# Stage one of a two-layer kernel: scan inputs ahead of attention, another order inside a tile with the rotation's sums on GpSimd, an interleaved end, row shifts ahead of row loads

## The diff under test

Point by point:

- One half row moves from behind the tiles to the end of tile 0 and one to the start of tile 1, so three are left behind the last tile.
- In a tile the next tile's k is projected later (after the transposes of p), q and v earlier; the rows on GpSimd all come behind the scaling of q and k. The half rows of the scan stand at other places among VectorE's operations.
- The rotation writes the cosine product to a tile in SBUF, and GpSimd adds both products (for q and k at once) ahead of its scaling. VectorE's two sums per tile are gone.
- At the opening the fourth tap of the convolution is a scaled copy on ScalarE, and the B, C and dt row product stands ahead of half the z products.
- At the end the scan's gates are applied to C's row and the last half row early, the output projection starts on the features that are ready, and the last FFN's down product moves behind the first transposes of stage two. The additions of x are on GpSimd.
- SyncE issues the three DMAs that shift x's rows ahead of the waits and loads of the scan's B rows.

```diff
@@ -221,11 +219,11 @@
     return ATT[g - 2] if g >= 2 else None
 
 
-POINTS = [(0, 1, p) for p in "BCD"] + [ATT_AT + (p,) for ATT_AT in ((0, 2), (0, 3), (1, 0), (1, 1), (1, 2)) for p in "ABCD"] \
-    + [(1, 3, p) for p in "ABCDE"] + [("tail", i) for i in range(4)]
+POINTS = [(0, 0, "D")] + [tile + (part,) for tile in ATT[1:] for part in "ABCD"] + [("tail", i) for i in range(3)]
 HALF_AT = {point: j for j, point in enumerate(POINTS)}
 HALVES = 2 * NS
 SLOTS = 4
+LAST_SLOT = 2 * ((HALVES - 1) % SLOTS)
 assert len(POINTS) == HALVES
 
 
...
                     load_next(sp, "keys")
                     FB.emptied(sp, ("k", 1, NT - 1))
                     load_next(sp, "decay_gates")
-                for part in "ABC":
-                    rows_free(sp, (l, t, part))
+                    sp.dma_start(xs[:, 0:2], x_rows[0][:, 0:2]).then_inc(x_again[0], 16)
                 FB.emptied(sp, ("wo", l, t))
                 sp.dma_start(xs[:, t, 0:P], xf[:, t, 0:P]).then_inc(shifted[l][t], 16)
                 sp.dma_start(xs[1:P, t, P:H], xf[0:P - 1, t, P:H]).then_inc(shifted[l][t], 16)
                 before = xf[P - 1:P, t - 1, P:H] if t else zero_row
                 sp.dma_start(xs[0:1, t, P:H], before).then_inc(shifted[l][t], 16)
-                rows_free(sp, (l, t, "D"))
+                for part in "ABCD":
+                    rows_free(sp, (l, t, part))
 
             load_next(sp, "values_gates")
-            FB.filled(sp, ("nT", 1, NT - 2))
-            sp.dma_start(xs[:, 0:NT - 1], x_rows[0][:, 0:NT - 1]).then_inc(x_again, 16)
-            FB.filled(sp, ("nT", 1, NT - 1))
-            sp.dma_start(xs[:, NT - 1], x_rows[0][:, NT - 1]).then_inc(x_again, 16)
-
-            FB.filled(sp, ("down", 1, NT - 1))
+            for i in range(2):
+                FB.filled(sp, ("nT", 1, NT - 2 + i))
+                sp.dma_start(xs[:, NT - 2 + i], x_rows[0][:, NT - 2 + i]).then_inc(x_again[1 + i], 16)
+
+            FB.filled(sp, ("h", 1, NT - 1, HIDDEN_BANKS - 1))
             load_next(sp, "down")
 
     @block.tensor
...
@@ -575,13 +574,13 @@
         def ssm_rows():
             pe.wait_ge(xa_ready, IC)
             loads_done(pe, "ssm_rates")
-            bank = MB.claim(pe, ("BCR",))
+            bank = FB.claim(pe, ("BCR",))
             for c in range(IC):
                 last = mm(bank[0:64 + DTR, :], bcr_w[:, c, :], xa[:, c, :], c == 0, c == IC - 1)
-            close(last, MB)
+            close(last, FB)
 
         def ssm_rates():
-            MB.emptied(pe, ("BCR",))
+            pe.wait_ge(steps_ready, 1)
             for c in range(IC):
                 bank = MB.claim(pe, ("dt", c))
                 close(mm(bank, dt_w[:, c * P:(c + 1) * P], bcr[:, 2, :], True, True), MB)
@@ -601,8 +600,6 @@
             n = (j + 1) // 2
             if n == 0:
                 pe.wait_ge(c_split, 1)
-            if n == 1:
-                MB.emptied(pe, ("z", IC - 1))
             bank = CB.claim(pe, ("Crow", n))
...
@@ -735,9 +735,10 @@
             features(0, t)
         ssm_inputs()
         project(0, 0, "qkv")
-        ssm_project("z", IC)
+        ssm_project("z", IC, range(2))
+        ssm_rows()
+        ssm_project("z", IC, range(2, IC))
         turn_qk(0, 0)
-        ssm_rows()
         for g, (l, t) in enumerate(ATT):
             ahead = ATT[g + 1] if g + 1 < TILES else None
             if g == 0:
@@ -746,41 +747,49 @@
                 features(*ahead)
             scores(l, t)
             if ahead:
-                project(*ahead, "qk")
+                project(*ahead, "q")
             turn_p(l, t, range(2))
+            ssm_row((l, t, "A"))
             if ahead:
                 project(*ahead, "v")
-            ssm_row((l, t, "B"))
             turn_p(l, t, range(2, PAIRS))
-            ssm_row((l, t, "C"))
+            if ahead:
+                project(*ahead, "k")
+            if g == 0:
+                ssm_mean()
             if behind(g):
                 ffn_hidden(*behind(g))
+            ssm_row((l, t, "C"))
             turn_sums(l, t)
-            if g == 0:
-                ssm_mean()
             attend(l, t)
             if behind(g):
                 ffn_down(*behind(g))
             if ahead:
                 turn_qk(*ahead)
+            if g:
+                ffn_in(*ATT[g - 1])
             attend_out(l, t)
             ssm_row((l, t, "D"))
-            if g:
-                ffn_in(*ATT[g - 1])
-        ssm_row((1, 3, "E"))
         ffn_hidden(1, 2)
+        ssm_row(("tail", 0))
+        ffn_down(1, 2)
         ffn_in(1, 3)
-        ssm_row(("tail", 0))
-        ssm_row(("tail", 1))
-        ffn_down(1, 2)
         ffn_hidden(1, 3)
-        ffn_down(1, 3)
-        ssm_row(("tail", 2))
-        ssm_row(("tail", 3))
         loads_done(pe, "ssm_out")
-        pe.wait_ge(gated_ready, IC)
-        for t in range(NT - 2):
-            ssm_out(pe, t)
+        CB.claim(pe, ("out", 0))
+        FB.claim(pe, ("out", 1))
+        for c in range(2):
+            pe.wait_ge(gated_ready, c + 1)
+            for t in range(NT):
+                ssm_out(t, c)
+        pe.wait_ge(last_gated, IC)
+        for t in range(NT):
+            for c in range(2, IC):
+                last = ssm_out(t, c)
+            if t == 1:
+                last.then_inc(out_done, 1)
+        close(last, FB)
+        later_steps["down"] = lambda: ffn_down(1, 3)
 
     @block.scalar
     def _(act):
...
+                bank = MB.filled(act, ("xb", f))
+                run(xb[:, f, CONV - 1:], bank, ACT.Identity, bias=cols["in_b"][:, f:f + 1])
+                free(run(y[:, f, :], bank, ACT.Identity, scale=conv_w[:, f, CONV - 1:CONV], bias=tap_b[:, f:f + 1]), MB)
 
         def conv_silus():
             for f in range(IC):
...
-            for i in range(3):
+            for i in (2, 0, 1):
                 last = run(bcr[:, i, :], bank[32 * i:32 * i + NS, :], ACT.Identity,
                            bias=small_b[32 * i:32 * i + NS, :])
-            free(last, MB)
+                if i == 2:
+                    last.then_inc(steps_ready, 1)
+            free(last, FB)
 
         def rate_exp(c):
             MB.emptied(act, ("dt", c))
...
@@ -887,7 +901,7 @@
             g = l * NT + t
             bank = FB.filled(act, ("qk"[i], l, t))
             if g:
-                act.wait_ge(ssq_ready, g)
+                act.wait_ge(rotated, g)
             run(sq[:, i, :], bank, ACT.Square).then_inc(sq_ready, 1)
 
         def values(l, t):
...
@@ -920,26 +934,25 @@
             ahead = ATT[g + 1] if g + 1 < TILES else None
             if ahead and ahead[0]:
                 features(*ahead)
-            decays((l, t, "A"))
-            for p in range(PAIRS - 1):
+            for p in range(PAIRS):
                 exps(p)
             if ahead:
                 square(*ahead, 0)
-            exps(PAIRS - 1)
+            take(0)
+            take(1)
+            if g == 0:
+                rates()
+            if ahead:
+                values(*ahead)
+            decays((l, t, "A"))
+            take(2)
+            if g:
+                inverse_deviation(*ATT[g - 1])
             if ahead:
                 square(*ahead, 1)
-            if g == 0:
-                rates()
-            take(0)
-            take(1)
+            take(3)
             widen_sums(g)
             decays((l, t, "B"))
-            if ahead:
-                values(*ahead)
-            take(2)
-            take(3)
-            if g:
-                inverse_deviation(*ATT[g - 1])
             if behind(g):
                 ffn_gates(*behind(g))
             tables.hold(ACT.Exp)
@@ -952,11 +965,9 @@
             decays((l, t, "C"))
             if ahead:
                 turned_qk(*ahead)
-            decays((l, t, "D"))
             if g:
                 ffn_features(*ATT[g - 1])
-            if g == 6:
-                stage_two_norms()
+            decays((l, t, "D"))
 
         def widen_sums(g):
 
...
@@ -1022,22 +1034,26 @@
         square(0, 0, 1)
         values(0, 0)
         conv_silus()
+        inverse_norms(0)
+        ssm_rows()
         gate_silus()
         tables.hold(ACT.Exp)
-        inverse_norms(0)
         turned_qk(0, 0)
-        ssm_rows()
         for l, t in ATT:
             attention(l, t)
-        decays((1, 3, "E"))
+        stage_two_norms()
+        ffn_gates(1, 2)
+        tables.hold(ACT.Exp)
+        decays(("tail", 0))
         inverse_deviation(1, 3)
-        ffn_gates(1, 2)
         ffn_features(1, 3)
+        decays(("tail", 1))
+        stage_two_decays(range(LH - UC))
+        ffn_gates(1, 3)
         tables.hold(ACT.Exp)
-        for i in range(3):
-            decays(("tail", i))
-        ffn_gates(1, 3)
-        stage_two_decays()
+        stage_two_steps()
+        FB.emptied(act, ("h", 1, NT - 1, HIDDEN_BANKS - 1))
+        stage_two_decays(range(LH - UC, LH))
 
     @block.vector
     def _(dve):
...
                         in1=y[:, f, :], op0=ALU.mult, op1=ALU.add).then_inc(conv_ready, 1)
+
```

(182 more changed lines are left out.)

102 lines of the change are left out of this document (58 added, 44 removed).

## The program it belongs to

```python
xn = _layernorm(x)
x = x + attn0(xn) + ffn0(xn)      # stage one
xn = _layernorm(x)
x = x + attn1(xn) + ffn1(xn)      # stage two

# attn0, "the scan": 512 features, 16 states, kernel of 4 taps
xb, z = split((normed @ in_w + in_b), 2)
xc = sum(xp[:, k:k + L, :] * conv_w[:, k] for k in range(CONV)) + conv_b
xa = silu(xc)
bc = xa @ bc_w + bc_b
Bm, Cm = bc[..., :N], bc[..., N:]
dt = clip(softplus((xa @ dtr_w + dtr_b) @ dt_w + dt_b), 0.001, 0.1)
a_bar = exp(dt[..., None] * a_diag)
bx = dt_mean * Bm[:, :, None, :] * xa[..., None]
h = a_t * h + bx_t                # for every t and state
y = einsum('bdn,bn->bd', h, c_t)
attn0 = (y * silu(z)) @ out_w + out_b

# ffn0, twice: window attention of 8 heads, then a gated FFN
h = shift_token(x)                # the second half of a row comes from the row before
q, k, v = split(h @ wqkv, 3)
q, k = rotary_xpos(l2norm(q) * qs, l2norm(k) * ksc)
x = x + local_attention(q, k, v) @ wo
h = layernorm(shift_token(x)) @ w1 + b1
a, g = split(h, 2)
x = x + (a * gelu(g)) @ w2 + b2
```

## The kernel as it stood

| what | us |
|---|---|
| time, median of 3 runs (lowest, highest) | 503.59 (502.69, 505.67) |
| time of the profiled execution | 502.58 |
| its span, slowest core | 500.8 |
| spans of cores 0, 1, 4, 5 | 479.6, 478.4, 481.3, 481.0 |
| spans of cores 2, 3, 6, 7 | 500.0, 500.1, 500.8, 500.8 |
| granted TensorE clock, cores 0 and 7 | 0.961, 0.911 of full |
| busy in the span: PE, DVE, ACT, POOL | 442.8, 314.2, 257.6, 223.4 |

### Profiler output for the unedited kernel

The page is one execution under the profiler, slowest core; times in us unless marked ns, Lnnn a source line. Parts: engine busy times, 40 slices in busy tenths (PEclk is TensorE's granted clock), DMA queues, the critical chain, the costliest instruction groups (busy, mean ns, idle before and its releaser), DMA issues.

```text
span 500.8 us, 6532 instructions; the slowest of 8 cores (478.4 to 500.8 us)
## 1 busy us (share of the span) xinstructions
PE 442.8 (88%) x2334; PEld 286.7 (57%) x2334; DVE 314.2 (63%) x528; ACT 257.6 (51%) x586; POOL 223.4 (45%) x129
## 2 busy tenths in 40 slices
PE   1696879679999799999799869999999999999997
PEld 1342325456757475858487647445445445778876
DVE  5393075988999898999887996500569003544231
ACT  2254283567777677787592682323275334353121
POOL 0191002876868688695779472034402001323320
PEclk9997799989999999999988768888887889999999
DMA  6889101110050101031572503000000000000000
GB/s 136 196 224 319 46 1 52 46 31 22 18 154 0 54 0 34 22 63 10 185 184 86 177 0 85 0 1 1 1 0 1 0 0 1 1 1 12 12 1 21
DMA packets 29334, 27.53 MB, mean 55 GB/s; under 512 B 14343, under 2 KB 24150, under 8 KB 29302
## 3 DMA queue, kind: packets, MB, share of 16 engines
q1 hardware_dynamic: 29302, 27.11, 20.2%
HBM read 25.50 MB, written 0.56 MB: 52 GB/s over the span
## 4 chain that ended last, share of the span: by engine, by line
PE 67%; DVE 16%; ACT 8%; issue 5%; DMA 2%; POOL 2%; SPq 0%; DVEq 0%; ACTq 0%; POOLq 0%
PE ps L1632 36%; PE ps L546 25%; DVE one_st L1118 8%; PE ps L555 2%; PE ps L488 2%; DVE one_qk L1048 2%; DVE ps L1048 1%; DVE one_st L1048 1%; ACT one_sm L789 1%; DMA one_xs<-in_L_attn_x 1%; DMA one_xs<-one_xf 1%; ACT L181 1%; PE ps L1640 1%; ACT one_dt L789 1%; DVE one_stat L1054 1%
## 5 line engine op out<-in xcount | busy, mean ns | idle before, releaser
L1369 POOL TENSOR_TENSOR one_y<-one_y,one_st 128x1024 f32<-128x1024 f32 x30 | 70.7, 2358 | 39.6 <-DVE one_st L1048 39.6
L1354 POOL TENSOR_TENSOR one_st<-one_brow,one_xa 128x1024 f32<-128x1024 f32 x32 | 75.2, 2355 | 15.5 <-DMA one_brow<-rows_b 11.6
L1118 DVE TENSOR_TENSOR_SCAN one_st<-ps,one_st 128x512 f32<-128x512 f32 x64 | 74.5, 1204 | 0.0
L789 ACT ACTIVATE ps<-one_dt 128x512 f32<-128x512 f32 x64 | 37.4, 603 | 31.2 <-DVE one_st L1118 31.1
L546 PE MATMUL ps<-one_wqkv,one_hT 128*128 128x512 f32 x96 | 46.1, 618 | 7.6 <-ACT one_sm L789 3.2
L546 PE MATMUL ps<-one_hid,one_w 128*128 128x128 f32 (+1 forms) x384 | 49.0, 286 | 2.6 <-ACT one_vv L789 1.9
L546 PEld LDWEIGHTS ps<-one_hid,one_w 128*128 128x128 f32 (+1 forms) x384 | 45.9, 187 | 5.7 <-ACT one_vv L789 2.9
L1048 DVE TENSOR_TENSOR one_st<-one_st,ps 128x1024 f32<-128x1024 f32 x30 | 36.4, 1215 | 1.9
L1344 POOL TENSOR_TENSOR one_qk<-one_qk,one_rnorm 128x1024 f32<-128x1024 f32 x8 | 15.2, 1902 | 44.7 <-ACT one_rnorm L789 37.4
L546 PE MATMUL ps<-one_w,one_hid 128*128 128x256 f32 (+2 forms) x96 | 29.3, 456 | 5.3 <-DVE one_hid L1259 5.3
L181 ACT ACT_TABLE_LOAD x24 | 30.8, 1283 | 5.8 <-PE ps L1632 4.7
(11 more groups left out here) (216 smaller groups left out, 898.4 us busy)
## 6 DMA issues: line engine op xcount, KB each, us to landing
one_brow<-rows_b SPq DMA_DIRECT2D x16, 256.0 KB, 4.6
one_wqkv<-in_L_ffn_wqkv SPq DMA_DIRECT2D x2, 1536.0 KB, 8.6
one_w<-in_L_ffn_w SPq DMA_DIRECT2D x2, 1364.0 KB
one_w<-in_L_ffn_w SPq DMA_DIRECT2D x2, 640.0 KB
one_in_w<-in_L_attn_in_w SPq DMA_DIRECT2D x1, 1024.0 KB, 8.3
one_wo<-in_L_ffn_wo SPq DMA_DIRECT2D x2, 512.0 KB, 6.3
two_wq<-in_L_attn_Wq SPq DMA_DIRECT2D x1, 1024.0 KB, 5.3
two_w1t<-in_W_turned SPq DMA_DIRECT2D x1, 1024.0 KB, 16.0
```

The source lines that it names most:

```text
L789: return nc.scalar.activation(out, src, func, **kw)
L1118: nc.vector.tensor_tensor_scan(s, decay[:, i % 2, :], s, 0.0, ALU.mult, ALU.add).then_inc(scanned, 1)
L1354: nc.gpsimd.tensor_tensor(st[:, slot:slot + 2, :], row, xa[:, 2 * half:2 * half + 2, :], ALU.mult)\
L1369: nc.gpsimd.tensor_tensor(rows, rows, st[:, slot:slot + 2, :], ALU.add).then_inc(y_added, 1)
```

## Expected

VectorE and TensorE were taken to bind together in the tiles, VectorE's half rows and the last FFN's handovers after them. Savings of 8 - 3.5 + 7 + 5 + 3 = 19.5 us, less 4 for the clock, gave 488 us, range 478 to 500.

## On the chip

The kernel now needs 8.4% less time.

| what | before | after |
|---|---|---|
| time, median (lowest, highest) | 503.63 (502.69, 505.67) | 474.25 (461.18, 489.86) |
| ratio after / before, 95% interval | | 0.9159 [0.909, 0.9228] |
| time of the profiled execution | 502.58 | 462.05 |
| its span, slowest core | 500.8 | 460.3 |
| busy: PE, DVE, ACT, POOL | 442.8, 314.2, 257.6, 223.4 | 410.3, 302.6, 259.9, 243.6 |

The executions of after fall in two groups, 461 to 463 us and 486 to 490 us; in the upper one two or four cores of one die show a lower clock (0.865 to 0.916) than the rest, and the ratio leaves those out. What is to be explained is the step from 503.6 to about 461.6, some 42 us.

A forecast was written before the change was run, and what follows sets the result against it.

The forecast's parts named there:

- I take 4 off, because denser work of TensorE may be met by a lower granted clock.: Whole kernel: 4 us of the 19.5 us saved are given back to a possibly lower granted clock of TensorE.
- Three us in the opening.: Opening: rows product ahead of part of z and one tap off VectorE save 3 of 18.07 us of waiting.
- The seven tiles 8 us faster, tile 1 3.5 slower: Tiles: 1.1 us saved in each of seven, 8 us; one more half row costs tile 1 3.5 us.
- The two VectorE sums of 0.69 us a tile: Tiles: two sums leave VectorE, 1.4 us a tile and 9.7 in seven; 1.1 us a tile counted.
- Two half rows less and 5 us of waits less at the end: End: two half rows leave, 7 us; TensorE's 4.51 us wait and part of the 2.92 us shift wait go, 5 us.
- The way to the other side: Tiles: GpSimd's sum of about 1.9 us in series costs 3 us in each of seven; about 517 us; slower 0.08.

## Looking back

### Why the prediction was wrong: right on the saved work but for its places, wrong on the sign of the clock

The forecast was 488 us (478 to 500): 19.5 us saved, 4 given back by a lower granted clock. The executions with the full clock on all cores took about 461.6, so 42 us were saved.

**The main cause.** Two parts of like size. About 24 us were saved on cores at full clock (core 0: 479.6 to 455.9 us), more than half of it in the opening. About 17 us more came from the clock: before, in the profiled execution, four cores ran some 160 us from the last tile of stage one on at 0.81 of TensorE's full clock (the stretch) and took 500.0 to 500.8 us, some 20 more than the rest; after, none did, and the slowest core took 460.3.

**"I take 4 off, because denser work of TensorE may be met by a lower granted clock."** This is the step that failed, with its sign. TensorE did become denser (on core 0 it was busy for 87% of the span, then for 90%), and the clock rose, from 0.911 to 0.974 on the slowest core. The page before showed the low digits of the clock over thirteen slices of the slowest core, and the view of the cores showed which four had them and what it cost, 21 us. These were rows to be priced as a stake of the change, up or down, and not a margin of 4 us. The stretch became rare, not impossible: in two of the five executions of after two and four cores had a low clock, took 481.5 to 488.1 us, and the time was 486.45 and 489.86 us. That this lies at the forecast is chance: the low clock cost these cores 22 to 36 us beside the others of their execution, and not 4.

What in the change takes the stretch away was narrowed by runs. A kernel with the opening alone has it (492.94 us). With a pause of 5.4 us put into tile 4 or into tile 1 it is still there. With the load of the hidden weights later, the same. With the opening, the half rows and the order in a tile, it's on nearly all cores. With the end added (and the sums still on VectorE) it's gone: 467.0 us, and cores of 456.4 to 467.6. So, as far as these runs show, it hangs on the new end of stage one (the last two of these kernels ran on different chips, but each chip showed the stretch with the old end), which among other things prepares stage two's rates and norms behind the last tile instead of at its start. Which line of that end does it wasn't tried. Where the stretch comes, it sets in 7 to 11 us after TensorE comes back from an idle time of 2.9 to 7.7 us in the last tile, and 3.5 to 7 us after its clock has gone from half to full. But after has such an idle time too, of 3.2 us (240.3 to 243.5 us), and the kernel with the new end and the sums on VectorE has one of 3.6 us (246.0 to 249.6 us), and no stretch follows. Idle time alone is therefore not the whole condition. Its place differs: with the old end it stands ahead of the transposes of p and of a hidden product of 48 matmuls, with the new one behind that product. Whether this matters wasn't tried, and the mechanism stays open.

The Trainium skill, TensorE: Matmul & The Clock Gate, "Part 1: The HAM clock gate", tells of a peak-current limiter that takes the whole die to 13/16 of the clock (1.95 GHz) once a third core of it runs dense matmuls, and holds it while the load lasts. 13/16 is 0.8125, and the trace agrees on this level. It does not agree on the rest: cores 2 and 3 of before were at 0.81 while cores 0 and 1, on the same die, had the full clock in the same work, and the stretch of core 7 ended between 412 and 425 us with TensorE busy for 13.00 of those 13 us. By the page's rule all eight cores would have come out near 500.8 us before, and after near 481.5 to 488.1, which its cores with a low clock took in other executions; the measured spans, 478.4 to 500.8 and 452.7 to 460.3, decide.

**"Three us in the opening."** Under-sized: 12.7 us. I saw that the rows product no longer stood behind all of z, and priced only that. The trace before also shows TensorE idle for 5.75 us until GpSimd had scaled q and k, and behind it, in order, the rows product, stretched to 5.17 us by the half clock of its first part. Taking that product ahead of the transposes of q and k removes a wait, a product's place and its slow clock together: it begins 12.8 us earlier. Done alone, the opening made the kernel 10.7 us faster (492.94 against 503.63) and all of it stayed to the end, so the engines had no slack later to swallow it. The wait for both layers' rope tables, the most visible one there, was worth 1 us (502.74).

**"The seven tiles 8 us faster, tile 1 3.5 slower": 4.5.** Measured 5.7 from the first tile to the last, on core 0. The five tiles 2 to 6 took 128.9 us in place of 135.4, which is 1.3 a tile where 1.1 was forecast, and VectorE's busy time in them fell from 126.9 to 121.5 us. Tiles 0 and 1 together took 0.7 us longer. The two VectorE sums of 0.69 us a tile were a fair price: with them put back as they were, the kernel took 467.0 us, 5.4 more. But this holds for the sum from PSUM only. With both operands in SBUF, the same sum of 0.69 us took up to 2.90 beside GpSimd's products of 2.37 and the kernel took 475.35. The half rows moved into tiles 0 and 1 were not free either: with the old order inside a tile they and SyncE's new order of issue cost 10 us (cores of 478.3 and 479.1 us against 467.0 to 469.0 with the opening alone), and GpSimd waited 12.0 us in tile 1 for loads of B's rows. With the new order beside them the two cores at full clock took 469.2 and 473.1.

The Trainium skill, SBUF — State Buffer, "SBUF: two separate sides", says that VectorE and GpSimd share a pair of ports as an exclusive lock for a whole instruction, where VectorE has two SBUF inputs and GpSimd reads SBUF. The traces agree: the sum with one operand in PSUM took 0.686 to 0.689 us in all 16 places, and the longest one from SBUF, 2.90 us, is within 0.69 + 2.37.

**"Two half rows less and 5 us of waits less at the end": 12.** Measured 5.5. Both waits did go: TensorE's 4.51 us ahead of the last down product, filled with the output product, and VectorE's 2.92 us for the last tile's row shift. But two others came inside the last tile. VectorE waits 2.82 us there for the row shift of the tile before, whose transfer took 9.10 us, issued 6.5 us after a load of 1,024 KB. And TensorE waits 3.27 us for VectorE's hidden product. The half rows were priced too high as well: from the last tile to stage two VectorE's busy time fell by 3.5 us (54.3 to 50.8) and not by 7, since the early gates and stage two's rates took their place in part. And VectorE's scaling in the layer norm, 0.41 us at the median, took 1.82 and 2.37 us at the two places behind the last tile's beginning, beside GpSimd (1.48 and 0.55 before).

**The way to the other side**, GpSimd's sum in series with the next transposes, did not come: the sum was longer than assumed (2.36 us where 1.9 was taken), but the kernel is shorter with it by 5.4 us. TensorE waited 5.3 us in all for the rows of q and k from GpSimd on core 0, against 8.3 before.

Adding up: 12.7 + 5.7 + 5.5 - 0.2 = 23.7 us against a forecast of 19.5. That the two are near is luck: the opening gave 9.7 more than forecast and the end 6.5 less. Taken alone from 503.6 us, these 23.7 give about 480, at the edge of the range; the rest, which came with the clock, put the time outside it.

### What to carry to other kernels

Read the granted clock of every core before pricing a change: where the slowest cores differ from the rest by a clock level, that difference can be as large as all the work that a change saves (here 21 us beside 24), and a reordering can remove or bring it. An opening of one-off steps deserves the same reading as the loop, since a product in order behind a stalled one moves by the whole stall when it is put ahead, and here each microsecond saved in it reached the end. When a sum moves between VectorE and GpSimd, look where its operands lie and not only at which engine has time. And when a wait seems to have stayed, check for which tile it is: here the old one had gone and a new one had come.

### What the runs showed of the hardware, unexpected

- A granted clock of 0.81 (between the 1.2 and 2.4 GHz levels) that comes by pairs of cores (2 and 3, 6 and 7 in one execution, others in the next), lasts 159 to 162 us each of the 54 times that the traces show it on a core (eight of them in the first tiles, on one chip), and ends by itself while TensorE stays busy: core 7 of before had 0.81 until 412 us and 1.00 from 425 on.
- It costs 21 us beside 480. A pause put in at 150 us brought TensorE to 0.50 for 5.5 us of its work, and the 0.81 came at 254.6 us all the same.
- A VectorE sum with both operands in SBUF can take 2.90 us in place of 0.69 beside GpSimd; with one in PSUM 0.69 at most.
- A row shift by DMA that was issued 6.5 us after a load of 1,024 KB took 9.10 us; the last tile's shift took 4.18 to 5.19 us in the kernel before. The load as the cause was not tried.
